# Reordered first loads, a bias vector turned on TensorE, a bias added by accumulating DMAs, and a reordered last iteration, in a fused attention and FFN kernel

### What does this kernel compute?

```python
W = cond_weights[condition]                        # 16 matrices of 32 x 32, one chosen per sequence
m = einsum('bct,bcd->bdt', x, W)                   # mix the 32 channels
q, k, v = split(m @ Wqkv + bqkv)                   # 512 -> 3 x 128
a = softmax(q @ k.T / sqrt(128)) @ v               # within one sequence: 32 x 32 scores
x = x + (a @ Wo + bo)                              # 128 -> 512
y = (x * (arange(512) < length)).sum(-1) / length  # masked mean of each row
gate = sigmoid(conv5(y))                           # over the 32 channels
h = x * gate                                       # 512 wide
h, w = mx_fp8(h), mx_fp8(ffn_weight)               # blocks of 32, power-of-two scale, e4m3 rounding
x = x + bfloat16(h @ w.T + ffn_bias)
```

### What does the change do?

It has four parts.

- The first loads are put in another order on their queues. The second half of the FFN weight and `bo` are loaded behind the small DMAs of `mix_w`, one of these goes from SyncE's queue to GpSimd's, and 35 matmuls on zeros run at the start in place of 30. VectorE's `lengths` stands ahead of its first block maxima, and `quantise(0)` ahead of the maxima of the second weight half.
- `bqkv` is loaded as three rows of 128 values and turned into columns by a TensorE transpose; before, a DMA wrote it 4 bytes at a time.
- `bo` is added to `x_sb` in place by a DMA with accumulation, once a unit, after the unit's mix; the GpSimd additions and the tile `xb` are gone.
- The last iteration is written out in another order on TensorE, ScalarE and VectorE, and unit 6 joins the units whose FFN output is added onto `out` by DMA.

Declarations and some unchanged lines are cut from the diff:

```diff
@@ -31,7 +31,7 @@
 P = 128
-WARM_START = 30
+WARM_START = 35
 SUB = 2
@@ -185,7 +187,7 @@
         stored = [sem(f"stored{t}") for t in range(SUB)]
-        FOLDED = UNITS - 2
+        FOLDED = UNITS - 1
         x2_stored = [[sem(f"x2_stored{u}_{t}") for t in range(SUB)] for u in range(FOLDED)]
@@ -283,7 +285,7 @@
                                 cond_w[bass.ds(k, 1)].rearrange("k c d -> (k c) d")) \
-                    .then_inc(mix_w_loaded[i], 16)
+                    .then_inc(loaded or mix_w_loaded[i], 16)
@@ -320,7 +322,6 @@
             gather_mix_w(nc.sync, 0, 0)
-            gather_mix_w(nc.sync, 0, 1, (JB - 1,))
             for u in range(1, UNITS):
@@ -334,9 +335,9 @@
             for t in range(SUB):
-                sp.wait_ge(stored[t], 16 * (UNITS - FOLDED))
+                sp.wait_ge(stored[t], 16)
                 for r in range(2):
-                    sp.wait_ge(added[r][t], 16 * (FOLDED // 2))
+                    sp.wait_ge(added[r][t], 16 * ((FOLDED + 1 - r) // 2))
@@ -355,18 +356,16 @@
             pool.wait_ge(mix_w_zeroed, 1)
+            gather_mix_w(nc.gpsimd, 0, 1, (JB - 1,), mix_w_rest_loaded)
             gather_mix_w(nc.gpsimd, 1, 1)
-            def residual(u, t0=0, t1=SUB):
-
-                pool.wait_ge(x_loaded[u], 32)
+            def add_bo(u):
+
                 if u == 0:
                     pool.wait_ge(bo_loaded, 16)
-                if u >= 2:
-                    pool.wait_ge(x2_done, SUB * (u - 2) + t1)
-                nc.gpsimd.tensor_tensor(xb[:, u % 2, t0:t1], x_sb[:, u, t0:t1],
-                                        bo_row[:].to_broadcast([P, t1 - t0, T]), ALU.add) \
-                    .then_inc(xb_done, t1 - t0)
+                pool.wait_ge(mix_done, SUB * (u + 1))
+                nc.gpsimd.dma_start(x_sb[:, u], bo_row[:].to_broadcast([P, SUB, T]),
+                                    accum_op=ALU.add).then_inc(bo_added[u], 16)
@@ -375,20 +374,14 @@
-            pool.wait_ge(amax_done, SUB)
-            residual(0, 0, 1)
+            add_bo(0)
             gather_mix_w(nc.gpsimd, 2, 1)
-            pool.wait_ge(prob_n_done, 1)
-            residual(0, 1, 2)
-            for s in range(UNITS + 1):
-                if is_unit(s + 1):
-                    pool.wait_ge(h_round_done if s else ysum_done, SUB * (s + 2) if s else SUB)
-                    residual(s + 1, 0, 1)
+            add_bo(1)
+            for s in range(UNITS + 2):
                 if 0 <= s - 3 < FOLDED:
                     accumulate(s - 3, 1)
-                if is_unit(s + 1):
-                    pool.wait_ge(ysum_done, SUB * s + 1)
-                    residual(s + 1, 1, 2)
+                if is_unit(s + 2):
+                    add_bo(s + 2)
                 if 0 <= s - 2 < FOLDED:
@@ -405,7 +398,11 @@
                 pe.wait_ge(x_loaded[u], 32)
-                pe.wait_ge(mix_w_loaded[SUB * u + t], 16 * JB)
+                if u == 0 and t == 1:
+                    pe.wait_ge(mix_w_loaded[t], 16 * (JB - 1))
+                    pe.wait_ge(mix_w_rest_loaded, 16)
+                else:
+                    pe.wait_ge(mix_w_loaded[SUB * u + t], 16 * JB)
                 if u >= 1:
@@ -523,7 +521,15 @@
+            def turn_bqkv():
+
+                pe.wait_ge(bqkv_loaded, 16)
+                pe.wait_ge(ident_done, 2)
+                nc.tensor.transpose(ps_wo[:, 0:3], bqkv_rows[:], ident_f[0:3, 0:3]) \
+                    .then_inc(bqkv_turned, 1)
+
             keep_warm(WARM_START)
+            turn_bqkv()
             mix(0, 0)
@@ -569,9 +575,9 @@
             attend(UNITS - 1)
-            ffn(UNITS - 3, 0)
             project_out(UNITS - 1, 0)
             project_out(UNITS - 1, 1)
+            ffn(UNITS - 3, 0)
             convolve(UNITS - 1)
@@ -589,23 +595,24 @@
         def _(act):
-            for v in range(WBLOCKS):
+            def load_ffn_w(v):
                 nc.scalar.dma_start(ffn_w_f[:, SUB * v:SUB * (v + 1)],
                                     ffn_w[TOK * v:TOK * (v + 1)].rearrange("(n p) t -> p n t", p=P)) \
                     .then_inc(ffn_w_loaded[v], 16)
-                if v == 0:
-                    nc.scalar.dma_start(bqkv_sb[:], bqkv.rearrange("(k d) -> d k", d=D),
-                                        allow_slow_non_contiguous=True).then_inc(bqkv_loaded, 16)
-                    nc.scalar.dma_start(bo_row[:, 0, :], bo.partition_broadcast(P)) \
-                        .then_inc(bo_loaded, 16)
+
+            load_ffn_w(0)
+            nc.scalar.dma_start(bqkv_rows[:], bqkv.rearrange("(k d) -> k d", d=D)) \
+                .then_inc(bqkv_loaded, 16)
             nc.scalar.dma_start(wqkv_f[:], wqkv.rearrange("(c p) f -> p c f", p=P)) \
                 .then_inc(wqkv_loaded, 16)
             act.wait_ge(warm_zeroed, 1)
             nc.scalar.activation(bias_rows[:], warm[:], ACT.Copy).then_inc(bias_rows_zeroed, 1)
             def scale_bq():
-                act.wait_ge(bqkv_loaded, 16)
-                nc.scalar.mul(bq_scaled[:], bqkv_sb[:, 0:1], QSCALE).then_inc(bq_done, 1)
+                act.wait_ge(bqkv_turned, 1)
+                nc.scalar.activation(bqkv_sb[:], ps_wo[:, 0:3], ACT.Copy).then_inc(bq_done, 1)
+                nc.scalar.activation(bq_scaled[:], ps_wo[:, 0:1], ACT.Copy, scale=QSCALE) \
+                    .then_inc(bq_done, 1)
@@ -646,7 +653,7 @@
                 if u == 0:
-                    act.wait_ge(bq_done, 1)
+                    act.wait_ge(bq_done, 2)
                 if u >= 2:
@@ -699,6 +706,8 @@
             gather_mix_w(nc.scalar, 0, 1, range(JB - 1))
+            load_ffn_w(1)
+            nc.scalar.dma_start(bo_row[:, 0, :], bo.partition_broadcast(P)).then_inc(bo_loaded, 16)
             nc.scalar.dma_start(wo_f[:], wo).then_inc(wo_loaded, 16)
@@ -740,17 +749,17 @@
             copy_v(UNITS - 1)
+            magnitude(UNITS, 0)
+            magnitude(UNITS, 1)
+            copy_o(UNITS - 1)
             copy_transposed(UNITS - 1)
-            magnitude(UNITS, 0)
-            copy_o(UNITS - 1)
-            magnitude(UNITS, 1)
             copy_ffn(UNITS - 3, 0)
             exp_gate(UNITS - 1)
             copy_ffn(UNITS - 3, 1)
-            copy_transposed(UNITS)
             magnitude(STEPS - 1, 0)
             magnitude(STEPS - 1, 1)
+            copy_transposed(UNITS)
             copy_ffn(UNITS - 2, 0)
@@ -833,11 +842,12 @@
             def residual_sum(u, t):
-                dve.wait_ge(xb_done, SUB * u + t + 1)
+                if t == 0:
+                    dve.wait_ge(bo_added[u], 16)
                 if u >= 3:
                     dve.wait_ge(x2_stored[u - 3][t], 16)
                 dve.wait_ge(wo_done, SUB * u + t + 1)
-                nc.vector.tensor_tensor(x2[:, u % 3, t, :], wo_bank(u, t), xb[:, u % 2, t, :],
+                nc.vector.tensor_tensor(x2[:, u % 3, t, :], wo_bank(u, t), x_sb[:, u, t, :],
                                         ALU.add).then_inc(x2_done, 1)
@@ -998,13 +1008,13 @@
             band_matrix()
+            lengths()
             block_max(0, 0)
             block_max(0, 1)
             block_limits(0)
+            quantise(0)
             block_max(1, 0)
             block_max(1, 1)
-            quantise(0)
-            lengths()
             bias_parts()
@@ -1025,7 +1035,7 @@
             block_max(2, 1)
-            for s in range(1, UNITS):
+            for s in range(1, UNITS - 1):
                 gate_open(s + 1)
@@ -1042,13 +1052,30 @@
                 masked_sum(s, 1)
-                if is_unit(s + 1):
-                    score_max(s + 1)
+                score_max(s + 1)
                 block_max(s + WBLOCKS, 0)
                 block_max(s + WBLOCKS, 1)
-            gate_open(UNITS + 1)
-            block_limits(UNITS + 1)
+            gate_open(UNITS)
+            softmax_inverse(UNITS - 1)
+            softmax_divide(UNITS - 1)
+            for j in range(JB):
+                softmax_turn(UNITS - 1, j)
+            block_limits(UNITS)
+            floor_step(UNITS)
+            round_sum(UNITS, 0)
+            round_sum(UNITS, 1)
+            residual_sum(UNITS - 1, 0)
+            residual_sum(UNITS - 1, 1)
+            masked_sum(UNITS - 1, 0)
+            masked_sum(UNITS - 1, 1)
+            round_back(UNITS)
+            clip_high(UNITS)
+            gate_open(STEPS - 1)
+            clip_low(UNITS)
+            block_max(STEPS - 1, 0)
+            block_max(STEPS - 1, 1)
+            block_limits(STEPS - 1)
             for t in range(SUB):
@@ -1056,9 +1083,8 @@
-            for u in (UNITS - 2, UNITS - 1):
-                for t in range(SUB):
-                    final_sum(u, t)
+            for t in range(SUB):
+                final_sum(UNITS - 1, t)
```

More of the change, by code:

```diff
@@ L100, in adaln_attn_ffn_kernel @@
         wq_t = sb("wq_t", [P, TC, N], BF16)
+        bqkv_rows = sb("bqkv_rows", [3, D], F32)
         bqkv_sb = sb("bqkv_sb", [P, 3], F32)
@@ L131, in adaln_attn_ffn_kernel @@
         ident_f = sb("ident_f", [P, P], F32)
```

(16 more changed lines are left out.)

### What does the profiler show before the change?

One profiled execution on the slowest core, in us unless ns is written; L12 is line 12 of the kernel. 1 busy time (PEld: TensorE's weight loads), 2 busy tenths in 40 slices (PEclk: granted clock), 3 DMA queues, 4 the chain that ended last, 5 costly groups with the idle time before them and its releaser, 6 DMA issues. The chain is left out here.

```text
span 145.2 us, 2704 instructions
## 1 busy us (share of the span) xinstructions
PE 123.3 (85%) x742; PEld 85.3 (59%) x742; DVE 118.1 (81%) x268; ACT 65.1 (45%) x154; POOL 36.8 (25%) x49
## 2 busy tenths in 40 slices
PE   6983799998999599999999999999988874086981
PEld 2333788867886388579578856965763451042340
DVE  6378864659899996988998999999999959973961
ACT  0530426354562346368429625842842491026450
POOL 6326201204204103320550065045105522002000
PEclk9998699999999959999999999999999999855799
DMA  2599523004040071084097046007501455003033
GB/s 94 165 387 314 160 49 107 5 12 143 4 141 17 3 258 36 3 251 121 6 234 203 5 120 150 21 21 175 98 0 19 74 86 94 18 5 72 0 144 144
DMA packets 11697, 14.38 MB, mean 99 GB/s; under 512 B 4770, under 2 KB 5282, under 8 KB 11682
## 3 DMA queue, kind: packets, MB, share of 16 engines
q1 hardware_dynamic: 7762, 8.65, 18.1%
q0 software_dynamic: 2016, 3.18, 13.2%
q10 hardware_dynamic: 1904, 2.37, 4.6%
HBM read 6.85 MB, written 7.34 MB: 98 GB/s over the span
## 5 line engine op out<-in xcount | busy, mean ns | idle before, releaser
L367 POOL TENSOR_TENSOR xb<-x_sb,bo_row 128x512 f32<-128x512 f32 x16 | 20.2, 1263 | 72.3 <-DVE h_round L950 43.3
L425 PE MATMUL ps_qk<-xc,wqkv_f 128*128 128x256 f32 x128 | 31.7, 393 | 0.9 <-ACT xc L624 0.8
L425 PEld LDWEIGHTS ps_qk<-xc,wqkv_f 128*128 128x128 f32 x128 | 24.5, 196 | 7.5 <-issue 4.6
L412 PE MATMUL ps_mix<-mix_w,x_sb 128*128 128x128 f32 x128 | 17.6, 294 | 2.8 <-DMA mix_w<-in_L_cond_weights_dram 2.8
L412 PEld LDWEIGHTS ps_mix<-mix_w,x_sb 128*128 128x128 f32 x128 | 16.7, 209 | 3.8 <-issue 3.7
L484 PE MATMUL ps_wo<-wo_f,o_t 128*128 128x512 f32 x30 | 15.5, 600 | 0.9 <-DVE x L840 0.5
L522 PE MATMUL ps_ffn<-wq_t,xq_t 128*128 128x512 bf16 x56 | 16.1, 415 | 0.0
L436 PE MATMUL ps_v<-xc,wqkv_f 128*128 128x256 f32 x64 | 15.3, 382 | 0.0
L849 DVE SCALAR_TENSOR_TENSOR masked<-pos_f,len_f,x 128x512 f32<-128x512 f32 x16 | 15.0, 940 | 0.3
L375 POOL DMA_DIRECT2D out_dram<-ffn_out x12 | 10.3, 861 | 16.7 <-ACT ffn_out L696 16.3
L696 ACT ACTIVATE ffn_out<-ps_ffn 128x512 bf16<-128x512 f32 x14 | 8.5, 605 | 12.2 <-PE ps_ffn L522 12.2
(11 more groups left out here) (80 smaller groups left out, 170.2 us busy)
## 6 DMA issues: line engine op xcount, KB each, us to landing
x_sb<-in_x_dram SPq DMA_DIRECT2D x7, 512.0 KB
out_dram<-x SPq DMA_DIRECT2D x12, 256.0 KB, 2.6
out_dram<-ffn_out POOLq DMA_DIRECT2D x12, 256.0 KB, 3.5
ffn_w_f<-in_L_ffn_weight_dram ACTq DMA_DIRECT2D x2, 512.0 KB, 6.3
out_dram<-result SPq DMA_DIRECT2D x4, 256.0 KB, 2.0
mix_w<-in_L_cond_weights_dram SPq DMA_DIRECT2D x53, 4.0 KB, 1.6
wqkv_f<-in_L_attn_Wqkv_dram ACTq DMA_DIRECT2D x1, 768.0 KB, 10.5
x_sb<-in_x_dram SPq DMA_DIRECT2D x2, 256.0 KB, 7.8
```

Source lines behind the costliest of these rows:

```text
L367: nc.gpsimd.tensor_tensor(xb[:, u % 2, t0:t1], x_sb[:, u, t0:t1], bo_row[:].to_broadcast([P, t1 - t0, T]), ALU.add) \
L412: mm = nc.tensor.matmul(ps_mix[t][:, c, :], x_sb[:, u, t, c * P:(c + 1) * P], mix_w[:, u, t, :], start=True, stop=True)
L425: mm = nc.tensor.matmul(ps_qk[:, which, :], wqkv_f[:, c, which * D:(which + 1) * D], xc[:, u % 2, c, :], start=(c == 0), stop=(c == TC - 1))
```

### What were the times without the change?

| what | value |
| --- | --- |
| median of 3 runs | 148.06 us (146.45 to 149.0) |
| the profiled execution: its own time | 146.9 us |
| its span in the profile | 145.2 us |
| TensorE matmul busy | 123.3 us (85%) |
| VectorE busy | 118.1 us (81%) |
| ScalarE busy | 65.1 us (45%) |
| GpSimd busy | 36.8 us (25%) |
| moved by DMA in the first four fortieths of the span | 94, 165, 387, 314 GB/s |

### Did it help?

Faster: a run takes 6.4% less time than it did.

The kernel after takes 136.86 us, the median of 10 runs (136.5 to 140.47); the kernel before took 147.4 us beside it (145.33 to 149.04, 10 runs). The ratio is 0.9359, with a 95% interval of 0.9327 to 0.9392: 9.4 us less (9.0 to 9.9), while the two medians differ by 10.5 us. The ratios leave out executions in a slower state, the medians keep them. The prediction of 142.6 us had the direction, and its range of 139.8 to 145.6 us ended 3 us above the result.

The account below looks back on a forecast made before the run. The prediction took TensorE to bound the loop. From 148.06 us it took 3.0 for the start, 0.5 for the loop and 2.0 for the end, giving 142.6 us, with a range of 139.8 to 145.6.

Parts of the forecast that it names:

- the step that failed worst: In the loop: without GpSimd additions VectorE no longer stretches, but TensorE bounds the loop, so 0.5 us for all units.
- the 1 us given back: Last iteration: unit 6's FFN, about 4 us at low clock, holds up the last transposes, leaving 2.0 of 3.05 us.
- The first term: Start: 0.75 MB less ahead of the first mixing matrices, about 1.9 us, so mix starts at about 11.5 us.
- The second term: Start: the first mix runs at full clock, about 2.0 us in place of 3.65, a gain of 1.6 us.
- The way to slower: GpSimd's queue: 4 MB more accumulating DMA delays additions onto `out`, about 1 us per unit, 150.5 us; slower over 2%: 0.04.

### Why the direction was right and the time 6 us too high

The change saved 9.4 us by the ratio of 0.9359 (the medians differ by 10.5). The causes are three: GpSimd's additions no longer stretch VectorE's operations (about 4.0 us), VectorE's waits for magnitudes in the last iteration are filled with work (4.3 us), and TensorE mixes the first unit at full clock (1.4 us in the traces). The prediction had 0.5, 2.0 and 3.0 us for them.

**The bias: GpSimd's additions held VectorE up, and the prediction priced that at 0.5 us.** In the kernel before, GpSimd added `bo` to `x` in 16 additions of 1.26 us. A VectorE operation with two inputs in SBUF that overlapped one took longer: clips 1.38 us in place of 0.68, masked sums 1.25 in place of 0.75. The residual sum, with one input in PSUM, kept its 0.69 us beside an addition. The Trainium skill, in "SBUF — State Buffer", section "Who interferes with whom", says that a VectorE instruction with two SBUF inputs contends with a GpSimd instruction that reads SBUF; the trace agrees, since the stretched operations ended about 0.55 us after the addition did, later than they would have ended undisturbed. With additions that nobody uses put back on GpSimd, VectorE's busy time rose from 109.8 to 119.6 us and the way from the attention output of unit 0 to that of unit 7 by 3.5 us. With the bias moved to DMAs alone, the kernel took 0.9751 of its time before, 3.7 us less, and its loop was as short as that of the whole change.

The prediction saw the stretched masked sum and counted only 0.5 us for all units, because TensorE was busy 16.75 of 17 us. This is the step that failed worst: that share was read between 74 and 91 us, in units 3 to 5, and was carried to all units. Where TensorE is full it holds: apart from the stretch between units 1 and 2 the loop gained 0.57 us in all. Between units 1 and 2 TensorE has no FFN yet and was busy 8.43 of 10 us with VectorE at 9.70. There VectorE's delay reached TensorE, the clock fell behind the wait, and eight matmuls took 3.32 us in place of 1.89. This one unit lost 2.72 us; with the additions back but no fall of the clock there, it lost 1.6, so about 1.1 us is the fall's, and no run shows that the additions bring it each time. Between units 6 and 7, without a mix, 0.7 us more went the same way. The part's size is about 4.0 us in the traces, eight times the predicted term.

**The last iteration: the wait was filled as predicted, and the gain was sized too low.** The prediction said that VectorE's wait of 3.05 us for the magnitudes would be filled with unit 6's rounding, and that 1 us of it would be given back by the FFN of unit 6 at the low clock: 2.0 us. The first half is right. Between unit 7's attention output and the first step of its quantisation VectorE worked 9.55 us before and 9.46 after, while the stretch went from 14.12 to 10.11 us: the waits went. The rounding and two clips of unit 6 (1.23, 0.68 and 0.69 us) no longer stand ahead of the masked sums, so the gate came 5.39 us behind the attention output in place of 9.33, and a clip, two block maxima and the limits fill the time behind it (4.79 us to the first step of the quantisation before, 4.72 after).

Two sizes were wrong. VectorE's wait of 1.38 us for the magnitudes of unit 6, which stood behind other copies on ScalarE, also shrank, to 0.25 us, and was not counted. And the 1 us given back did not come: TensorE waited 1.48 us for the masked sums where it had waited 6.18, the clock was at full speed from 120 to 126 us, and four of that FFN's matmuls took 1.03 us. In the kernel with the old start and the new last iteration they took 1.92 us, and the last transposes still started 0.06 us after their data. The whole part is worth 4.3 us, the difference between two kernels that share the start and the loop and differ in the last iteration.

Both reorderings are needed for it. With VectorE's order alone put back, the kernel took 0.9578 of the kernel before against 0.9359, about 3.2 us more: the way to the first step of the quantisation grew by 2.13 us, unit 6's FFN ran at the low clock, and the last transposes started 2.0 us after their data. There the predicted delay by that FFN did come. With ScalarE's copy alone put back ahead of the magnitudes, the kernel took 0.9394, 0.5 us more and within the intervals; the way grew by 0.34 us. With the whole old last iteration it grew by 4.35 us, more than the two together.

**The start: right in sign, one term of two.** The prediction took 1.9 us from 0.75 MB less ahead of the first mixing matrices, and 1.6 us from a mix at full clock. The first term is zero: the mix began at 13.28 us before and at 13.51 after, and between 13.0 and 13.6 us in all nine kernels. Its premise did not hold either. The moved loads still went out at 6.89 and 7.38 us, and by the first mix the DMAs had moved 3.2 MB in both kernels. The four matrices that this mix waits for stand on SyncE's queue, were issued from 4.46 us on in both, and that queue's small DMAs landed 5.2 us (before) and 5.1 us (after) behind their issue, by the median of those in the first 14 us. Whether they land earlier with less traffic beside them was not tried.

The second term is right: the mix took 3.65 us before and 2.02 after, and unit 0's attention output came 1.39 us earlier. With 30 zeros and all else of the change the kernel took 0.96 of the kernel before, 3.5 us more than with 35, so with the new loads the five zeros are worth the whole of the start. The kernel with all of the old start took 0.9499, about 2 us more than the change; no gain of the load order can be seen. The old loads with 35 zeros were not run. Part of this is chance: in the traces unit 0's attention output came between 27.04 and 30.08 us with 30 zeros, and with 35 between 26.93 and 27.25 in four kernels and at 30.09 in the fifth.

**The way to slower did not come.** The prediction priced a busy GpSimd queue at 8 us. The software queue's share of the DMA engines rose from 13.2 to 33.8%, each addition of `bo` landed 5.3 us after its issue (the median), and no residual sum waited for it.

The sum by traces: about 1.4 us of the start, 4.0 of the bias and 4.3 of the last iteration, 9.7 us, beside 9.4 us by the ratio. The experiments that undo one part each do not add up to that: about 2 us for the start, 5.4 for the idle additions, and 4.8 to 7.5 for the last iteration. They overlap. The kept execution of the idle additions, for one, also lost 2.9 us at its start, as the kernel with 30 zeros did.

### What carries over to other kernels?

Read which engine binds in each unit, the first ones and the last above all, and not in the full loop alone: stretched operations that went with a loss of 0.6 us over five stretches of the loop went with 2.7 us in the one stretch where TensorE had less to do. To price a wait that will be filled, add up the engine's work and its waits over the whole stretch, from the event ahead of the moved work to the one behind the wait. A load that is moved back in its queue is not gone: see whether it still goes out before the event you want earlier. An addition on GpSimd beside VectorE operations with two SBUF inputs is not free, even when nobody waits for its result; an accumulating DMA was.

### What did the runs show of the hardware?

- Whether TensorE's clock fell at the first products followed its idle time ahead of them, with one exception. After waits of 1.75, 1.78, 2.10 and 2.28 us it stayed at 2.4 GHz (mix 2.02 us, the products for q and k 3.69 us). After 2.78 and 3.03 us it was at 1.2 GHz in the mix (granted clock 0.50 from 14 to 16 us; 3.65 and 3.41 us) and back for q and k. After 2.92 and 4.01 us it fell later and for longer (0.50 from 15 to 21 us; mix 2.94 and 2.96 us, q and k 5.67 and 5.64 us). The exception is 3.34 us, in the kernel with the bias by DMA alone: the granted clock stayed at 1.00 (2.37 and 3.69 us).
- More zeros at the start made the kernel faster, though TensorE still waited behind them: 35 in place of 30 were worth 3.5 us by the ratios. In the traces the wait behind 35 zeros was 1.75 to 2.92 us, behind 30 2.78 to 4.01 us.
- Eight accumulating DMAs of 512 KB into SBUF, with GpSimd busy 1.2 us for each issue, left VectorE's masked sums at 0.745 to 0.753 us, all 16 of them.
